# Basis loads on 96 partitions, 16-bit one-hots, and counts stored in ten pieces

**Trace summary.** The page is one execution under the profiler, slowest core; times in us unless marked ns, Lnnn a source line. Parts: engine busy times, 40 slices in busy tenths (PEclk is TensorE's granted clock), DMA queues, the critical chain, the costliest instruction groups (busy, mean ns, idle before and its releaser), DMA issues.

```text
span 2412.1 us, 36415 instructions
## 1 busy us (share of the span) xinstructions
PE 2200.1 (91%) x13669; PEld 1886.1 (78%) x13669; DVE 1638.5 (68%) x3599; ACT 1153.2 (48%) x1826; POOL 549.6 (23%) x402
## 2 busy tenths in 40 slices
PE   2678884899999999999999999999999999999999
PEld 1454443789988888998888999888899888877887
DVE  7989996548877646877754787765588775244234
ACT  4116668337773335775333777433477633322321
POOL 3400000016650003663000665100266400000000
PEclk9899996899999999999999999999999999999999
DMA  7699998211112202003101110320210231031023
GB/s 167 172 220 208 202 224 260 83 51 33 32 36 78 71 19 63 22 22 105 61 29 30 43 43 1 113 71 9 57 37 22 79 105 45 1 112 46 1 67 103
DMA packets 67182, 189.53 MB, mean 79 GB/s; under 512 B 6737, under 2 KB 7185, under 8 KB 66505
## 3 DMA queue, kind: packets, MB, share of 16 engines
q1 hardware_dynamic: 63318, 180.50, 28.0%
q10 hardware_dynamic: 3699, 6.76, 0.9%
HBM read 155.15 MB, written 32.07 MB: 78 GB/s over the span
## 4 chain that ended last, share of the span: by engine, by line
PE 70%; DVE 11%; issue 6%; ACT 6%; DVEq 3%; DMA 3%; SPq 1%; POOL 0%; ACTq 0%
PE PS L1039 10%; PE PS L1067 9%; PE PS L958 6%; PE PS L960 6%; PE PS L959 6%; PE PS L1053 6%; PE PS L944 5%; PE PS L948 4%; PE PS L945 4%; PE PS L1195 4%; PE PS L1205 4%; DVE chunk_hot L1660 2%; DVEq L1696 2%; ACT prob L1423 1%; PE PS L879 1%
## 5 line engine op out<-in xcount | busy, mean ns | idle before, releaser
L785 POOL TENSOR_SCALAR prob<-prob,inv_den 125x1000 f32<-125x1000 f32 x160 | 444.5, 2778 | 0.0
L773 POOL TENSOR_TENSOR rstd<-var_eps,neg_half 125x2 f32<-125x2 f32 x45 | 33.4, 743 | 954.6 <-DVE var_eps L1584 954.6
L1423 ACT ACTIVATE prob<-prob,neg_max 125x1254 f32<-125x1254 f32 x160 | 215.4, 1346 | 56.8 <-DVE neg_max L1916 56.6
L1911 DVE CUSTOM_DVE_ANT_0 prob<-PS,sbias 125x1254 f32<-125x1254 f32 x160 | 233.1, 1457 | 9.8 <-issue 7.1
L1067 PE MATMUL PS<-pT_hi,v_hi 125*128 125x250 f32 x800 | 236.1, 295 | 0.0
L1930 DVE TENSOR_TENSOR pT_lo<-PS,pT_hi 125x1000 fp32r<-125x1000 f32 x160 | 191.1, 1195 | 50.7 <-ACT pT_hi L1440 50.7
L1067 PE MATMUL PS<-pT_lo,v_hi 125*128 125x250 f32 x800 | 224.1, 280 | 0.0
L1067 PE MATMUL PS<-pT_hi,v_lo 125*128 125x250 f32 x800 | 222.4, 278 | 0.0
L1053 PE MATMUL PS<-ident,prob 125*125 125x125 f32 x1600 | 201.1, 273 | 5.6 <-DVE pT_lo L1933 5.6
L1053 PEld LDWEIGHTS PS<-ident,prob 125*125 125x125 f32 x1600 | 195.5, 188 | 12.7 <-issue 7.6
L1438 ACT ACTIVATE pT_hi<-PS 125x1000 fp32r<-125x1000 f32 x160 | 161.8, 1011 | 81.4 <-PE PS L1053 81.4
(11 more groups left out here) (329 smaller groups left out, 5725.2 us busy)
## 6 DMA issues: line engine op xcount, KB each, us to landing
basis_t<-in_L_gnn_basis_dram SPq DMA_DIRECT2D x32, 1920.0 KB, 16.0
sbias<-score_bias SPq DMA_DIRECT2D x40, 548.6 KB
adj<-adj SPq DMA_DIRECT2D x20, 546.9 KB
w_lo_raw<-in_L_gnn_m_w_dram SPq DMA_DIRECT2D x8, 1024.0 KB, 6.8
score_bias<-cnt SPq DMA_DIRECT2D x10, 548.6 KB
adj<-count_t SPq DMA_DIRECT2D x10, 546.9 KB
xc<-x_lat SPq DMA_DIRECT2D x12, 448.0 KB
x_first<-x_lat SPq DMA_DIRECT2D x10, 448.0 KB
```

The lines of the kernel that those rows point to most:

```text
L785: pool.tensor_scalar(prob[u % 3][:, 0:SPLIT], prob[u % 3][:, 0:SPLIT], inv_den[0:T, u % 4:u % 4 + 1], None, ALU.mult)\
L1423: act.activation(prob[u % 3][:], prob[u % 3][:], ACT.Exp, bias=neg_max[0:T, u % 4:u % 4 + 1], accum_out=den[0:T, u % 4:u % 4 + 1]).then_in ...
L1911: v.tensor_tensor_reduce(prob[u % 3][:].rearrange("p (j s) -> p j s", j=3), PS[0:T, 0:3, 0:SB], sbias[p % 2][a][:].rearrange("p (j s) -> p ...
```

**Starting point.**

| what | value |
|---|---|
| time, median of 3 runs (lowest to highest) | 2405.82 us (2404.52 to 2407.23) |
| profiled execution: its own time, and its span | 2413.9 us, 2412.1 us |
| granted TensorE clock, mean of the span (400 to 450 us) | 0.981 (0.64) |
| busy over the span: TensorE, VectorE, ScalarE, GpSimd | 91%, 68%, 48%, 23% |
| first and last sort matmul on the chain (L835) | 55.76 us, 161.16 us |
| first and last counting matmul on the chain (L854) | 170.76 us, 362.16 us |
| first modulation on the chain after the biases (L1742) | 427.97 us |
| DMA share and rate, 0 to 100, 100 to 200, 200 to 300, 300 to 400 us | 0.66 at 146 GB/s, 0.98 at 234, 0.92 at 201, 0.93 at 235 |
| TensorE and VectorE busy, 200 to 300 us | 83.11 us, 100.00 us |
| basis loads | 32 of 1920 KB, median 16.0 us to landing |

**Task.**

```python
h = relu(layernorm(x))
for i in range(4):                            # attention along the edges, 4 heads
    y = layernorm(h) * (1 + c @ s1_w[i] + s1_b[i]) + c @ b1_w[i] + b1_b[i]
    q, k, v = y @ wq[i] + bq[i], y @ wk[i] + bk[i], y @ wv[i] + bv[i]
    e = softmax over the edges of a source of (q[src] . k[dst]) / sqrt(128)
    h = h + segment_sum(e * v[dst], src) @ wo[i] + bo[i]
    h = h + relu(cond_layernorm(h) @ m_w1[i] + m_b1[i]) @ m_w2[i] + m_b2[i]
x = x + h
g = relu(layernorm(x))
for l in range(2):                            # relational layers
    w = einsum('rb,bio->rio', att[l], basis[l])       # 2 relations, 30 bases of 512 x 512
    msg_r = sigmoid(g @ gate_w[l][r]) * g @ w[r]
    g = segment_sum over src of msg_(edge_type)[dst] + g @ root[l] + bias[l]   # relu after l = 0
return x + g
```

**Patch.** Basis loads: 80 loads of 768 KB (five groups of six bases) on 96 partitions, four rows (8 KB) to a partition, into six buffers, in place of 32 loads on 120 partitions; the weight rows of the relations are stored in the order in which they come, and put in order by their load. Loads of the small weights go from the SyncE to the ScalarE queue. Sort: source and target go through one-hots of 16 bits in two matmuls per column, in place of one coded number of 32 bits; the place one-hots of 16 columns are made in one VectorE step and multiplied by source and target in two more. Counting: the target one-hots of two groups are made in one step. Counts: stored straight from the count matrix, two buckets at a time and node row by node row, in place of ScalarE copies by tile; the relational layers load a tile's columns from it, 125 numbers in a piece. Score biases: one VectorE step, the minimum of the logarithm and its multiple, in place of a ScalarE Relu and a VectorE step, into three buffers.

```diff
-    QL = 8
-    SORT_BATCH = 8
-    Q = D // 4
+    GROUP_B, GROUP_I = 6, 16
+    NBG = B // GROUP_B
+    assert NBG * GROUP_B == B
+    GP = GROUP_B * GROUP_I
+    GR = 4 * GROUP_I
+    RING = 6
+    SORT_BATCH = 16
+    ECP = -(-EC // SORT_BATCH) * SORT_BATCH
...
-        dst_hot = [m(f"dst_hot{i}", [128, 2, 128], bf16) for i in range(2)]
+        dst_hot = [m(f"dst_hot{i}", [128, 128, 4], bf16) for i in range(2)]
         count_add = [m(f"count_add{i}", [T, SW], i16) for i in range(2)]
...
-        chunk_hot = [m(f"chunk_hot{i}", [128, SORT_BATCH, TC]) for i in range(2)]
+        src_place = [m(f"src_place{i}", [128, 128, SORT_BATCH], f16) for i in range(2)]
+        dst_place = [m(f"dst_place{i}", [128, 128, SORT_BATCH], f16) for i in range(2)]
+        chunk_hot = [m(f"chunk_hot{i}", [128, SORT_BATCH, TC], f16) for i in range(2)]
...
         SORT_BATCHES = -(-EC // SORT_BATCH)
-        STEPS_FIRST = 2 * QL
-        QUADS_SORT = [b for b in range(SORT_BATCHES) if b % 10]
-        QUADS_COUNT = [n for n in range(NG) if n % 8 in (1, 4, 7)]
+        LOADS_FIRST = NBG
+        LOADS_SORT = [2 + b % 2 for b in range(SORT_BATCHES)]
+        LOADS_COUNT = [n % 2 for n in range(NG)]
...
-        NW = 2 * (Q // 16)
-        NL = 2 * (Q // QL)
+        NW = 2 * (D // GR)
+        NL = NW * NBG
...
-                w = rel_w[l, :, n, :, :] if n < R else (root1, root2)[l].rearrange("(c p) d -> p c d", p=128)
-                sp.dma_start(wr_raw[n][:], w).then_inc(w_in[n].sem, 16)
+                if n == R:
+                    sp.dma_start(wr_raw[n][:], (root1, root2)[l].rearrange("(c p) d -> p c d", p=128)).then_inc(rel_in[n], 16)
+                else:
+                    for k in range(D // GR):
+                        p0 = GR * (k % 2)
+                        sp.dma_start(wr_raw[n][p0:p0 + GR, k // 2, :],
+                                     rel_w[l, k, :, :].rearrange("(j r i) d -> r i j d", j=4, r=R)[n]).then_inc(rel_in[n], 16)
...
                 for r0, r1 in ROWS:
-                    sp.dma_start(adj16[n % 2][r0:r1, :, :], adj[n % NT, r0:r1, :, :]).then_inc(r_adj_in[n % 2], 16)
+                    sp.dma_start(adj16[n % 2][r0:r1, :, :], adj[r0:r1, :, T * (n % NT):T * (n % NT + 1)]).then_inc(r_adj_in[n % 2], 16)
 
...
             def load_bases(n):
-                l, q0 = divmod(n * QL, Q)
-                if n >= 3:
-                    sp.wait_ge(basis_used, n - 2)
-                rows = (basis1, basis2)[l].rearrange("b (i q k t) d -> (b i) q k t d", i=4, k=4, t=4)
-                t = q0 % 16 // 4
-                sp.dma_start(basis_t[n % 3][:].rearrange("p (k t) d -> p k t d", k=4),
-                             rows[:, q0 // 16, :, t:t + 2, :]).then_inc(basis_in[n % 3], 16)
+                group, g = divmod(n, NBG)
+                l, k = divmod(group, NW // 2)
+                if n >= RING:
+                    sp.wait_ge(basis_used, n - RING + 1)
+                rows = (basis1, basis2)[l].rearrange("(b g) a d -> g b a d", g=NBG)[g][:, GR * k:GR * (k + 1), :]
+                sp.dma_start(basis_t[n % RING][:], rows.rearrange("b (i j) d -> i b (j d)", j=4)).then_inc(basis_in[n % RING], 16)
...
+            for n in range(NL):
                 load_bases(n)
-            sp.dma_start(fw1[:], f_w1).then_inc(fw_in, 16)
-            sp.dma_start(fw2[:], f_w2).then_inc(fw_in, 16)
...
                     load_w(0, wq, wq_raw, 2)
 
+            sp.wait_ge(basis_used, NL)
+            load_mods(0, ((s1_w, s1_b), (b1_w, b1_b)))
+            load_w(0, wv, wv_raw, 1)
+            load_x(1, x_second)
+            load_bv(0)
+            sp.wait_ge(count_added, NG)
             for t in range(NT):
-                sp.wait_ge(count_t_done, t + 1)
-                if t == max(QUADS_BIAS - 1, 0):
-                    sp.wait_ge(basis_used, NL)
-                    load_mods(0, ((s1_w, s1_b), (b1_w, b1_b)))
-                    load_w(0, wv, wv_raw, 1)
-                    load_x(1, x_second)
-                    load_bv(0)
+                k = slice(2 * t, 2 * t + 2)
                 for r0, r1 in ROWS:
-                    sp.dma_start(adj[t, r0:r1, :, :], count_t[t % 2][r0:r1, :, :]).then_inc(adj_stored[t % 2], 16)
+                    sp.dma_start(adj[r0:r1, k, :], count[r0:r1, k, 0:N]).then_inc(adj_stored, 16)
                 sp.wait_ge(sbias_ready, t + 1)
                 for r0, r1 in ROWS:
-                    sp.dma_start(score_bias[t, r0:r1, :], cnt0[t % 2][r0:r1, :]).then_inc(sbias_stored[t % 2], 16)
+                    sp.dma_start(score_bias[t, r0:r1, :], biases[t % 3][r0:r1, :]).then_inc(sbias_stored[t % 3], 16)
             wait(sp, w_lo_done, "setup", 0)
+            for i in range(3):
+                sp.wait_ge(sbias_stored[i], 32 * SBIAS_TILES[i])
...
-            def relation_steps(first, count):
-
-                for step in range(first, first + count):
-                    n, row = divmod(step, 16)
...
-                    if q == 0:
-                        pe.wait_ge(basis_in[load % 3], 16 * (load // 3 + 1))
-                    turn, quad = row // 4, row % 4
-                    g = pe.matmul(PS[32 * quad:32 * (quad + 1), 6 + n % 2, :],
-                                  att_z[n // (NW // 2)][:, 24 - 8 * turn:56 - 8 * turn],
-                                  basis_t[load % 3][:, 2 * quad + turn % 2, :], start=(turn == 0), stop=(turn == 3))
-                    if q == QL - 1:
-                        g.then_inc(basis_used, 1)
+                    pe.wait_ge(basis_in[load % RING], 16 * (load // RING + 1))
+                    for j in range(4):
+                        mm = pe.matmul(PS[32 * j:32 * (j + 1), 6 + n % 2, :],
+                                       att_z[n // (NW // 2)][:, g, :, :].rearrange("p r i -> p (r i)"),
+                                       basis_t[load % RING][:, j, :], start=(g == 0), stop=(g == NBG - 1))
+                    mm.then_inc(basis_used, 1)
 
             def hidden(weights, inputs, done):
                 for j, (c0, cn) in enumerate(CH):
                     z = pe.matmul(PS[0:C, j, 0:cn], weights[:], inputs[:, c0:c0 + cn], start=True, stop=True)
...
+                    for bank, place in ((5, src_place), (4, dst_place)):
+                        g = pe.matmul(PS[:, bank, 0:TC], place[b % 2][:, :, i], chunk_hot[b % 2][:, i, :],
+                                      start=(c == 0), stop=(c == EC - 1))
                 g.then_inc(sort_used, 1)
-                if b == 12:
+                if b == 6:
                     pe.wait_ge(silu_done, 1)
...
-                    step += 4
+                relation_loads(load, LOADS_SORT[b])
+                load += LOADS_SORT[b]
 
             pe.wait_ge(cond_hi, 1)
...
-                        g = pe.matmul(PS[0:T, 3 * b + j, 0:SB], dst_hot[b][:, h, 0:T],
+                        g = pe.matmul(PS[0:T, 3 * b + j, 0:SB], dst_hot[n // 2 % 2][:, 0:T, 2 * b + h],
                                       src_hot[b][:, h, SB * j:SB * (j + 1)], start=(h == 0), stop=(h == 1))
                 g.then_inc(count_ps, 1)
...
-                    relation_steps(step, 4)
-                    step += 4
+                relation_loads(load, LOADS_COUNT[n])
+                load += LOADS_COUNT[n]
 
             pe.wait_ge(group_out, NG)
...
+            act.dma_start(fw1[:], f_w1).then_inc(fw_in, 16)
+            act.dma_start(fw2[:], f_w2).then_inc(fw_in, 16)
...
             for t in range(NT):
-                if t >= 2:
-                    act.wait_ge(adj_stored[t % 2], 32 * (t // 2))
-                act.activation(count_t[t % 2][:], count[:, :, T * t:T * (t + 1)], ACT.Copy).then_inc(count_t_done, 1)
...
                 act.activation(logs[t % 2][:, 0:8 * T].rearrange("p (b s) -> p b s", b=2), PS[0:T, k0:k0 + 2, 0:4 * T], ACT.Ln,
...
                 if t == 1:
                     w_high(wk_hi, wk_raw, 0, "setup", 0)
...
+            link(v.scalar_tensor_tensor(edge_place[:, 0:EC], pos_c[:], -128.0, pos[:], ALU.mult, ALU.add))
             v.tensor_reduce(large[:], grp[0:1, :], AX.X, ALU.max).then_inc(pos_ready, 1)
 
+            v.wait_ge(x_sums, 2 * NT + 1)
             for b in range(SORT_BATCHES):
                 if b >= 2:
                     v.wait_ge(sort_used, b - 1)
+                c = slice(SORT_BATCH * b, SORT_BATCH * (b + 1))
+
+                def by_slot(edges):
+                    return edges[:, c].unsqueeze(1).to_broadcast([128, 128, SORT_BATCH])
+
                 for i in range(min(SORT_BATCH, EC - SORT_BATCH * b)):
-                    c = SORT_BATCH * b + i
-                    v.tensor_scalar(place_hot[b % 2][:, i, :], slot_no[:, 0:128], pos_p[:, c:c + 1], None, ALU.is_equal)
-                    last = v.tensor_scalar(chunk_hot[b % 2][:, i, :], slot_no[:], pos_c[:, c:c + 1], code[:, c:c + 1],
-                                           ALU.is_equal, ALU.mult)
-                last.then_inc(sort_hot, 1)
```

(141 more changed lines are left out.)

165 lines of the change are left out of this document (75 added, 90 removed).

**After the run.** Faster: a run takes 2.3% less time than it did.

The changed kernel takes 2350.66 us (median of four runs, 2346.04 to 2353.49) against 2406.53 us for the kernel before (median of four runs as well): a ratio of 0.9767, with a 95% interval of 0.9755 to 0.9780. The profiled execution took 2352.55 us. The two profiled executions lie 61.3 us apart, the medians 55.9 us: that of the kernel before, at 2413.9 us, lies 7 us above its median.

What follows compares the result with a forecast made beforehand. VectorE was taken to set the pace of sort and counting, basis loads close behind. Savings of 28 + 8 + 20 + 3, about 59 us, gave 2,347 us, range 2,318 to 2,382.

Steps and rivals of the forecast that it cites:

- Sort: Edge sort, about 56 to 163 us: 16-bit forms save VectorE about 49 us, counted as 28 because loads must pass too.
- the small loads: Front part: moving fw loads to the other queue gives a few us, entered as 3 in the sum.
- Basis loads: Sort stage: thirty loads (24 MB) and node transfers must pass, so 28 us counted; 234 GB/s given for the sort.
- Counting: Edge counting, 171 to 365 us: two 242 ns dst_hot steps per group become half a 512-element step; 8 us counted.
- Biases: Score biases, 365 to 428 us: ten ScalarE copies, their store waits and ten Relu passes go; 20 us less.
- The end: Last 350 us: counts load in 250-byte pieces; with two buffers a load has about 14 us, so no loss.
- the slower kernel that was feared: Twenty count loads of 24 us each make every tile wait 5 us; time near 2,447 us; slower 0.06.

**Why the prediction was right, and where its steps were off.**

The kernel became 55.9 us faster, and 59 were forecast. The main cause is that the sort, the counting and the score biases wait less: the one-hots of sort and counting take less of VectorE's time (and the sort's matmuls less of TensorE's), the basis loads come in faster beside them, and ScalarE's copies of the counts are gone. With the old sort alone put back the kernel took 2373.2 us instead of 2350.7, with the old basis loads alone 2368.2 us, with the old target one-hots of the counting alone 2366.1 us, with the copies of the counts alone 2359.3 us. These four, 22.6, 17.5, 15.4 and 8.6 us, add up to 64.1 us, a little more than the 55.9 us gained together.

- **Sort, 28 us forecast (and 3 for the small loads), 35.8 us measured to the first counting matmul.** The forecast took VectorE's saving as 49 us, the difference of the summed step times, and let the basis loads take back 21 of it. The forms were sized well: 260 ns and 1.2 us were estimated, 263 ns (median) and 1.21 us measured. The saving was not: the records of successive steps overlap, and the 81.6 us of chunk_hot held two steps of 10.8 us in which VectorE stood still beside GpSimd. By the starts of undisturbed steps VectorE's work fell from 76 to 63 us, and the time it stood beside GpSimd from 23.5 to 10.6 us, 26 us together. Another 10 us are VectorE's wait for TensorE's first batch, which the changed kernel does not have. This division was read from the traces, not tested by a run of its own, and with the old forms of the sort put back the standstill stayed as short as 12.9 us. The loads took back less than was forecast: with the old ones put back counting began only 4.4 us later. What the forecast left out is TensorE, 94% busy from 100 to 150 us before, whose sort matmuls now take half the time per column (2.87 us for 16 columns, 2.85 us for 8 with the old sort). So the 28 us came near the measured 35.8 partly by luck.
- **Basis loads.** The forecast took their rate as it was. From 50 to 300 us the changed kernel moved 254 GB/s, with the old loads put back 235. The page "DMA: Bandwidth & Descriptors" of the Trainium skill says, under "Why a DMA increments its semaphore by 16 and not by 1", that a transfer runs on the largest number of engines up to 16 that divides the slowest dimension of both its access patterns. That is 15 for the old order, with 120 rows, and 16 for the new one, with 16 and 96. By that rule 6.7% more would be expected, an estimate. The measured 8% lie near it, but no run here shows the single engines, and the length of the pieces changed as well.
- **Counting, 8 us forecast, 15.4 us measured.** The mis-sized step is how soon TensorE's own work, said to be near VectorE's, would cap the gain. It does cap it: from 200 to 300 us TensorE is now 99.6% busy. But the cap lies at 1.80 us per group, and the kernel before took 1.96 us, with VectorE 100% busy. With the four small steps per pair of groups put back the stage took 191.3 us again.
- **Biases, 20 us forecast, 19.5 us measured.** The size was right. Of the named causes, ScalarE's copies and the waits for their stores, put back alone, cost 8.2 us of the stage; the other 11 us lie in what else changed there, as the Relu passes, the later place of the value weights and a third buffer, which were not told apart.
- **Small loads, a few us forecast, nothing measured.** With them put back on the SyncE queue, behind six basis loads, the kernel took 2352.4 us, within the noise of 2350.7.
- **The end, no loss forecast, 7.2 us lost.** The forecast gave a count load in pieces of 250 bytes about 14 us of slack, and that held: TensorE waited for counts at one tile of twenty, and the slower kernel that was feared, with a wait of 5 us at every tile, did not come. What the forecast missed is the third tile, whose count load stands on the SyncE queue behind the second layer's relation weights. These are now 17 loads in place of three, most with 0.59 us of issue, about 11.5 us in all; TensorE waited 5.4 us and ran the next 20 matmuls in 6.4 us instead of 4.65. With one count load moved ahead of them the next tile waited 5.0 us, and the time stayed at 2350.5 us. With contiguous count loads the wait and the slower matmuls together cost 6.6 us in place of 6.9, with the old weight loads 1.9 us.

The total came close because errors offset each other: a gain in the sort and the counting that was sized too low, against a loss at the end that was not foreseen.

**What to carry to other kernels.**

Where several limits stand close together, as VectorE's steps, TensorE's matmuls and the basis loads do in the sort here, size each before crediting a change of one, and put each back alone: ahead of the counting the new sort with the old loads kept 31.4 of the 35.8 us gained, the new loads with the old sort 17.8, and a run that puts back two engines' work at once does not say which of them held. Read the median and the longest step of a group, not the mean alone: a mean of 520 ns over a median of 371 ns meant two steps of 10.8 us, spent beside another engine's work. Where records of successive steps overlap, take the work from their starts: 0.27 and 0.37 us in the records were 0.487 us per pair. And when one load becomes many, look for the load that stands behind them in the same queue.

**What the runs showed of the hardware.**

VectorE stood still beside GpSimd's work. The kernel before, VectorE and GpSimd in the timeline (start us, us):

```profile
60.31 10.83 DVE L1660 TENSOR_SCALAR chunk_hot<-slot_no,pos_c,code 128x196 f32<-128x196 f32 x1
60.42 13.47 POOL L751 TENSOR_TENSOR z<-z,z 16x1250 f32<-16x1250 f32 x1 [29.89 <-ACT z L1282]
...
73.84 10.73 POOL L765 MEMSET count<- 125x12540 f32 x1
73.90 10.79 DVE L1660 TENSOR_SCALAR chunk_hot<-slot_no,pos_c,code 128x196 f32<-128x196 f32 x1
...
84.80 0.37 DVE L1660 TENSOR_SCALAR chunk_hot<-slot_no,pos_c,code 128x196 f32<-128x196 f32 x1
```

A chunk_hot step of 0.37 us takes 10.8 us, twice: once early in GpSimd's multiplication of 13.47 us, once until the end of its memset. In the changed kernel:

```profile
42.76 5.18 POOL L759 TENSOR_TENSOR z<-z,z 16x1250 f32<-16x1250 f32 x1 [12.18 <-ACT z L1300]
...
45.29 3.73 DVE L1681 TENSOR_TENSOR src_place<-place_hot,edge 128x2048 f16<-128x2048 f16 x1
47.88 10.57 POOL L773 MEMSET count<- 125x12540 f32 x1
48.95 1.21 DVE L1682 TENSOR_TENSOR dst_place<-place_hot,edge 128x2048 f16<-128x2048 f16 x1
50.08 11.00 DVE L1674 TENSOR_SCALAR chunk_hot<-chunk_no,pos_c 128x196 f16<-128x196 f16 x16
...
62.25 1.22 DVE L1681 TENSOR_TENSOR src_place<-place_hot,edge 128x2048 f16<-128x2048 f16 x1
```

Here the multiplication takes 5.18 us, in the kernel with the old sort 21.85 us, and 2.86 us in the kernel with the small loads put back: its length differed with what VectorE ran beside it. The 16 chunk_hot steps, 2.96 us elsewhere, take 11.00 us, one of them 8.44 us until the memset ends; but dst_place, with two tensor inputs, passes beside the same memset in 1.21 us, while src_place waited for the multiplication (3.73 us, 1.22 us elsewhere). The page "SBUF — State Buffer" of the Trainium skill has this under "Who interferes with whom": VectorE and GpSimd share a pair of ports, and an instruction that gets it keeps it to its end; a tensor-scalar step contends for it when it runs in a mode that takes both ports, and a step with two inputs from SBUF contends with a GpSimd instruction that reads SBUF, not with one that only writes it. The three cases of the changed kernel agree with it. The first 10.83 us of the kernel before are not explained by it: the multiplication beside it took 2.86 us elsewhere, and why both engines stood there is not shown.
